# Expert layer of a small vision transformer: second products with 384 moving columns, three half-unit banks for the first ones, gates spread from DRAM

## The edit

The second products of a tile take the rounded weight and its rest as one moving operand of 384 columns, so that two of the three products of a tile become one matmul. The part with the rest goes into the right half of a bank, and each of the five tiles now has a bank of its own (0, 1, 6, 7, 2). At the end ScalarE copies the right halves to SBUF (corr), and GpSimd adds them to h; the last pair's second products stay at 192 columns. The first products use banks 3, 4 and 5 in turn, one for each half of 296 tokens, and are signalled and read by halves. The gates of the first pair are spread as before; the gates of all experts are also written to a DRAM scratch, and those of the later pairs are read back with one row spread over the partitions, by four transfers a pair, into two sets of three buffers. ScalarE reads the third unit's gated half earlier. Some semaphores are merged.

```diff
+        (corr,) = placed(r_att_raw, ("corr", [P, TILES, EMBED], F32))
...
-        (gate_bc,) = placed(r_att_w, ("gate_bc", [P, 4, TOKENS], F32))
+        (gate_bc,) = placed(r_att_w, ("gate_bc", [P, 2 * UNITS, TOKENS], F32))
...
+
+        def up_bank(unit, part, hf):
+
+            return ps[:, UP_BANKS[(4 * unit + 2 * part + hf) % len(UP_BANKS)], 0:HALF]
+
+        def two_sums(t):
+
+            return ps[0:rows_of(t), SUM_BANKS[t], 0:2 * EMBED]
+
+        def sums_of(k, part):
+
+            cols = slice(part * EMBED, (part + 1) * EMBED)
+            if k == 2:
+                return ps[0:LAST, SUM_BANKS[4], cols]
+            return ps[:, SUM_BANKS[2 * k]:SUM_BANKS[2 * k] + 2, cols]
+
+        def rows_pair(tensor, k):
+
+            return tensor[0:LAST, TILES - 1, :] if k == 2 else tensor[:, 2 * k:2 * k + 2, :]
...
+            gate_rows = v_dram.rearrange("t c -> (t c)")[0:EXPERTS1 * TOKENS].rearrange("(e t) -> e t", t=TOKENS)
+
+            def pair_gates_in(p):
+
+                for u, rows, expert in ((0, slice(0, P), 0), (1, slice(0, P), 1), (2, slice(0, REST), 0), (2, slice(REST, P), 1)):
+                    row = gate_rows[2 * p + expert:2 * p + expert + 1, :].broadcast_to([rows.stop - rows.start, TOKENS])
+                    sp.dma_start(gate_bc[rows, UNITS * (p % 2) + u, :], row).then_inc(gate_in[p % 2], 16)
+
+            sp.wait_ge(gt_rows, 2)
+            sp.dma_start(gate_rows, score_rows[:]).then_inc(gates_out, 16)
+            sp.wait_ge(gates_out, 16)
+            pair_gates_in(1)
             for p in range(RING, PAIRS + 1):
                 if p < PAIRS:
-                    sp.wait_ge(lin_done, UNITS * (p - RING + 1))
+                    sp.wait_ge(lin_done, 2 * UNITS * (p - RING + 1))
                     pair_up_in(p)
+                sp.wait_ge(hid1_ready, UNITS * (p - 2))
+                pair_gates_in(p - 1)
                 if p > RING:
                     sp.wait_ge(down1_done, UNITS * (p - RING))
                     pair_down_in(p - 1)
...
+            pool.wait_ge(y_ready, TILES)
+            for k in range(3):
+                pool.wait_ge(gt_rows, 2 + k + 1)
+                pool.tensor_tensor(rows_pair(h, k), rows_pair(h, k), rows_pair(corr, k), ALU.add).then_inc(y_ready, 1)
...
-                    mm(token_out(t), gate_t[:, t * P:t * P + rows_of(t)], b2, part == 0 and t % 2 == 0, False)
+                    mm(two_sums(t)[:, 0:EMBED], gate_t[:, t * P:t * P + rows_of(t)], b2, part == 0, False)
...
-            def broadcast_gate(p, expert, hf):
-
-                if p or expert or hf:
-                    pe.wait_ge(bc_ready, p * 4 + 2 * expert + hf)
-
-                pick = cut(cm_hi, MULT_AT, "pick") if p == 0 else pair_weights(p)[:, 0, UP1_N - 2:UP1_N]
+            def broadcast_gate(expert, hf):
+
+                if expert or hf:
+                    pe.wait_ge(bc_ready, 2 * expert + hf)
+                pick = cut(cm_hi, MULT_AT, "pick")
                 mm(ps[:, 7, 0:HALF], pick[:, expert:expert + 1].broadcast_to([P, P]), gate_t[:, hf * HALF:(hf + 1) * HALF],
                    True, True).then_inc(bc_done, 1)
...
-            def up1_unit(p, col, bank, signal, between=None):
+            def free_up_bank(unit, part, hf):
+
+                unit, at = divmod(4 * unit + 2 * part + hf - len(UP_BANKS), 4)
+                if unit >= 0:
+                    read = lin_read if at >= 2 else glu_ready if unit < 2 else act1_ready
+                    pe.wait_ge(read, 2 * unit + at % 2 + 1)
+
+            def up1_unit(unit, part, signal, between=None):
+                p, u = divmod(unit, UNITS)
+                col = part * UNITS + u
                 for hf in range(2):
                     if hf and between:
                         between()
-                    for k, (mov, ch, part) in enumerate(features(hf * HALF, HALF)):
+                    free_up_bank(unit, part, hf)
+                    for k, (mov, ch, w) in enumerate(features(hf * HALF, HALF)):
                         at = ch * 2 * UNITS * P + col * P
-                        last = mm(ps[:, bank + hf, 0:HALF], pair_weights(p)[:, part, at:at + P], mov, k == 0, k == 4)
-                last.then_inc(signal, 1)
+                        last = mm(up_bank(unit, part, hf), pair_weights(p)[:, w, at:at + P], mov, k == 0, k == 4)
+                    last.then_inc(signal, 1)
 
             def down1_unit(unit):
                 pe.wait_ge(hid1_lo_ready, unit + 1)
                 p, u = divmod(unit, UNITS)
                 slot, w, at = unit % (2 * UNITS), pair_weights(p), UP1_N + u * EMBED
-                down(hid1_hi[:, slot, :], hid1_lo[:, slot, :], w[:, 0, at:at + EMBED],
-                     w[:, 1, at:at + EMBED], False, False).then_inc(down1_done, 1)
+                for t in range(TILES):
+                    mm(two_sums(t), hid1_hi[:, slot, t * P:t * P + rows_of(t)], w[:, :, at:at + EMBED], False, False)
+                for t in range(TILES):
+                    last = mm(two_sums(t)[:, 0:EMBED], hid1_lo[:, slot, t * P:t * P + rows_of(t)], w[:, 0, at:at + EMBED],
+                              False, False)
+                    if unit == UNITS * (PAIRS - 1) - 1 and t % 2:
+                        last.then_inc(sums_done, 1)
+                last.then_inc(down1_done, 1)
...
             for unit in range(UNITS * PAIRS):
...
-                if unit:
-                    pe.wait_ge(glu_ready if unit <= 2 else act1_ready, unit)
-                up1_unit(p, u, 3, glu_done, (lambda: turn_scores(1, EXPERTS1, gate1_done)) if unit == 0 else None)
+                up1_unit(unit, 0, glu_done, (lambda: turn_scores(1, EXPERTS1, gate1_done)) if unit == 0 else None)
 
                 if unit == 2:
                     pe.wait_ge(gt_lo, 2)
-                    broadcast_gate(p, 0, 0)
-                elif u < 2 and unit >= 2:
-                    broadcast_gate(p, u, 0)
-                if unit:
-                    pe.wait_ge(lin_read, unit)
-                between = (lambda: broadcast_gate(0, 0, 1)) if unit == 2 else None
-                up1_unit(p, UNITS + u, 5, lin_done, between)
+                    broadcast_gate(0, 0)
+                elif unit == UNITS:
+                    broadcast_gate(1, 1)
+                between = (lambda: broadcast_gate(0, 1)) if unit == 2 else None
+                up1_unit(unit, 1, lin_done, between)
                 if unit == 1:
                     turn_gates()
                 elif unit == 2:
-                    broadcast_gate(p, 1, 0)
+                    broadcast_gate(1, 0)
+                elif unit == UNITS:
+                    pe.wait_ge(bc_ready, 4)
+                    pe.wait_ge(gt_rows, 2)
                     open_sums(0)
                     open_sums(1)
-                    broadcast_gate(p, 1, 1)
-                elif u < 2 and unit:
-                    broadcast_gate(p, u, 1)
                 if unit >= UNITS:
                     if u == 0:
                         pe.wait_ge(down1_lo, p)
                     down1_unit(unit - UNITS)
 
             pe.wait_ge(down1_lo, PAIRS)
-            down1_unit(UNITS * (PAIRS - 1))
-
+            pe.wait_ge(hid1_lo_ready, UNITS * (PAIRS - 1) + 1)
             w = pair_weights(PAIRS - 1)
+            for t in range(TILES):
+                if t % 2 == 0:
+                    pe.wait_ge(gt_rows, 2 + t // 2 + 1)
+                for stat, part in ((hid1_hi, 0), (hid1_hi, 1), (hid1_lo, 0)):
+                    last = mm(two_sums(t)[:, 0:EMBED], stat[:, UNITS, t * P:t * P + rows_of(t)],
+                              w[:, part, UP1_N:UP1_N + EMBED], False, False)
+            last.then_inc(down1_done, 1)
...
-            act.wait_ge(lin_done, 1)
-
-            act.activation(halves(lin[:, 0, :]), ps[:, 5:7, 0:HALF], ACT.Identity, bias=lin_b1[:, UNITS:UNITS + 1]).then_inc(lin_read, 1)
+            def linear(unit):
+                p, u = divmod(unit, UNITS)
+                at = UNITS + p * 2 * UNITS + u
+                for hf in range(2):
+                    act.wait_ge(lin_done, 2 * unit + hf + 1)
+                    if unit >= 2 and hf == 0:
+                        act.wait_ge(prod_ready, unit - 1)
+                    act.activation(lin[:, unit % 2, hf * HALF:(hf + 1) * HALF], up_bank(unit, 1, hf), ACT.Identity,
+                                   bias=lin_b1[:, at:at + 1]).then_inc(lin_read, 1)
+
+            linear(0)
...
-            def keep_gate(p, expert, hf):
-                act.wait_ge(bc_done, p * 4 + 2 * expert + hf + 1)
+            def gate_rows():
+                copy(score_rows[:, 0:4 * P], ps[0:EXPERTS1, 0, 0:4 * P]).then_inc(gt_rows, 1)
+                copy(score_rows[:, 4 * P:], ps[0:EXPERTS1, 1, 0:LAST]).then_inc(gt_rows, 1)
+
+            def keep_gate(expert, hf):
+                act.wait_ge(bc_done, 2 * expert + hf + 1)
                 cols, mix = slice(hf * HALF, (hf + 1) * HALF), slice(expert * REST, (expert + 1) * REST)
-                if hf == 0 and p:
```

(122 more changed lines are left out.)

## The program it belongs to

```python
t = xf * jax.lax.rsqrt(jnp.mean(xf * xf, axis=-1, keepdims=True) + EPS) * scale
g = t @ gate_w.T + gate_b
vals, idx = jax.lax.top_k(g, K)                     # K = 4 of E = 16
w = jax.nn.softmax(vals, axis=-1) / K
full_w = jnp.zeros((T, E), jnp.float32).at[jnp.arange(T)[:, None], idx].set(w)
h = jnp.einsum('th,ehf->tef', t, w1) + b1
h = _swiglu(h)                                      # min(glu, 7) * sigmoid(1.702 * glu) * (clip(lin) + 1)
y = jnp.einsum('tei,eih->teh', h, w2) + b2
out = jnp.einsum('teh,te->th', y, full_w) * K
return x + out
```

## The kernel as it stood

| | |
|---|---|
| Time, median of 3 runs (lowest to highest) | 324.92 us (324.06 to 325.20) |
| Profiled execution: its time, its span | 324.96 us, 323.2 us |
| Granted TensorE clock, mean | 0.993 |
| Busy: TensorE matmul, VectorE, ScalarE, GpSimd | 309.6, 223.1, 156.0, 117.6 us |
| Chain of waits: TensorE, VectorE, ScalarE | 80%, 10%, 4% of the span |
| ScalarE copy of 128x296 from PSUM | 412 ns, 64 of them |

### Profiler output for the unedited kernel

The page is one execution under the profiler, slowest core; times in us unless marked ns, Lnnn a source line. Parts: engine busy times, 40 slices in busy tenths (PEclk is TensorE's granted clock), DMA queues, the critical chain, the costliest instruction groups (busy, mean ns, idle before and its releaser), DMA issues.

```text
span 323.2 us, 6343 instructions
## 1 busy us (share of the span) xinstructions
PE 309.6 (96%) x2537; PEld 290.7 (90%) x2537; DVE 223.1 (69%) x481; ACT 156.0 (48%) x288; POOL 117.6 (36%) x134
## 2 busy tenths in 40 slices
PE   7989999989999999999899999879999999999995
PEld 7989988958999999997887798859999999999994
DVE  3678966686957786659745678665667777677665
ACT  5529922324222222212942324776676565757571
POOL 5061493836000917002654504004162836531000
PEclk9999999999999999999999999989999999999999
DMA  7999245011017070003037000050337072520001
GB/s 258 418 362 333 102 154 195 3 23 77 0 34 312 1 270 0 2 0 135 8 130 268 2 2 0 1 193 5 138 132 259 11 270 77 194 73 2 0 3 56
DMA packets 9101, 36.38 MB, mean 113 GB/s; under 512 B 928, under 2 KB 1648, under 8 KB 8432
## 3 DMA queue, kind: packets, MB, share of 16 engines
q1 hardware_dynamic: 5536, 21.03, 18.4%
q0 software_dynamic: 3536, 14.95, 13.0%
HBM read 35.52 MB, written 0.45 MB: 111 GB/s over the span
## 4 chain that ended last, share of the span: by engine, by line
PE 80%; DVE 10%; ACT 4%; issue 2%; DMA 1%; POOL 1%; SPq 0%; DVEq 0%; ACTq 0%
PE ps L573 76%; PE ps L706 2%; DMA w_raw<-in_w_embed 1%; DVE hid_lo L1161 1%; ACT gate_bc L964 1%; PE ps L737 1%; DVE hid L1161 1%; DVE prod L1557 1%; DVE stats L1173 1%; DVE n L1203 1%; ACT hid_hi L964 1%; DVE lin L1562 1%; POOL rstd L435 1%; DVE h L1161 1%; DVE h L1483 1%
## 5 line engine op out<-in xcount | busy, mean ns | idle before, releaser
L458 POOL TENSOR_TENSOR f<-f_raw,f 128x386 fp32r<-128x386 f32 (+2 forms) x76 | 76.3, 1032 | 65.3 <-DMA f<-in_ffn 54.1
L573 PE MATMUL ps<-x_hi,f 128*128 128x296 f32 x288 | 65.0, 307 | 3.4 <-ACT act L1106 2.2
L573 PE MATMUL ps<-x_rest,f 128*128 128x296 f32 x288 | 63.0, 300 | 0.0
L1161 DVE TENSOR_TENSOR hid_lo<-hid,hid_hi 128x592 fp32r<-128x592 f32 (+1 forms) x49 | 41.8, 856 | 29.4 <-ACT hid_hi L964 28.7
L573 PE MATMUL ps<-f,hid_hi 128*128 128x192 f32 (+1 forms) x480 | 60.4, 268 | 0.4 <-DVE hid_lo L1161 0.2
L573 PEld LDWEIGHTS ps<-f,hid_hi 128*128 128x128 f32 (+1 forms) x480 | 56.6, 183 | 0.9 <-DVE hid_lo L1161 0.5
L573 PEld LDWEIGHTS ps<-x_hi,f 128*128 128x128 f32 x288 | 46.4, 191 | 4.6 <-issue 3.3
L573 PEld LDWEIGHTS ps<-x_rest,f 128*128 128x128 f32 x288 | 47.2, 190 | 0.0
L573 PE MATMUL ps<-x_lo,f 128*128 128x296 f32 x144 | 43.3, 301 | 0.0
L1061 ACT ACTIVATE hid<-ps,cl 128x592 f32<-128x592 f32 x24 | 18.2, 756 | 49.5 <-PE ps L573 48.6
L964 ACT ACTIVATE gate_bc<-ps 128x296 f32<-128x296 f32 x64 | 24.7, 412 | 23.6 <-PE ps L573 23.4
(11 more groups left out here) (168 smaller groups left out, 527.3 us busy)
## 6 DMA issues: line engine op xcount, KB each, us to landing
f_raw<-in_ffn SPq DMA_DIRECT2D x8, 769.0 KB, 4.2
f<-in_ffn POOLq DMA_DIRECT2D x8, 769.0 KB, 6.0
f_raw<-in_ffn SPq DMA_DIRECT2D x4, 1344.0 KB, 6.0
f<-in_ffn POOLq DMA_DIRECT2D x4, 1344.0 KB, 7.6
f_raw<-in_ffn SPq DMA_DIRECT2D x8, 288.0 KB, 5.4
f<-in_ffn POOLq DMA_DIRECT2D x8, 288.0 KB, 5.8
px_raw<-in_x SPq DMA_DIRECT2D x6, 296.0 KB, 5.3
a_raw<-in_att SPq DMA_DIRECT2D x1, 1152.0 KB, 8.4
```

The costliest lines, as they stand in the source:

```text
L458: last = pool.tensor_tensor(lo[:, at:to], raw[:, at:to], hi[:, at:to].bitcast(F32), ALU.subtract)
L573: return pe.matmul(o, lhs, rhs, start=start, stop=stop, skip_group_check=True)
L1161: return dve.tensor_tensor(o, a, b, op)
```

## Measured

The edit saved 0.84% of the run time.

The median is 322.01 us (19 runs, 320.32 to 323.15) beside 325.1 us for the kernel before (19 runs, 323.19 to 326.49). The ratio is 0.9916, with a 95% interval of 0.9899 to 0.9934: the kernel is faster by 0.8%, 2.7 to 3.1 us, about half of what was forecast.

A forecast was written before the change was run, and what follows sets the result against it. TensorE was taken to set the pace in the gated units: 3.2 us and 3.6 us saved, less 0.5 us at the opening and half of 1.5 us at the end, net 5.6 us, giving 319.3 us (316.5 to 323.0).

The forecast's parts named there:

- 0.5 us for the banks: At the opening, three banks for four halves make TensorE wait earlier for the first units' readers: about 0.5 us lost.
- 3.2 us for the columns: Second products in the gated units: five of 384 columns replace ten of 192, saving 0.16 us a unit, 3.2 in twenty.
- 3.6 us for the gates: Gate broadcasts in the last layer's gated units: 26 products of 296 columns leave TensorE, saving 3.6 us.
- the other side: Slower kernel, 327 us: each long loop turn stops TensorE and the opening loses 3 us with lowered clock; slower given 0.11.
- The price of a product: Second products on TensorE: one 384-column product estimated at 0.178 us, scaled from 296 columns, so five take 0.89 us.
- this loop: In the units, hid_lo, clip, product, weighing on VectorE, then hid_hi on ScalarE limits the gain; one turn 4.96 us, others shorter.
- 6.8 forecast: In twenty gated units, TensorE's savings from second products and gate broadcasts together: 6.8 us.
- A delay of the gates at first use: The gates' way through DRAM ends near their first use; a delay there would be paid once, no size given.
- half of 1.5 us: At the end, three copies of rest sums precede a hid_hi on ScalarE: 1.5 us, half estimated on the path.

## Review

### Why the gain was half of the forecast

**The main cause.** The ring of three banks costs 4.1 us. With the second products put back to 192 columns and the freed bank given to the ring, the kernel took 317.79 us; with the same products and three banks 321.89 us (by the ratios to the kernel before the difference is 3.8 us); the change, three banks and 384 columns, 322.01 us. So gates from DRAM, reading by halves and the new order in the opening, with four banks, are worth 7 us against the kernel before; giving up the bank takes 4.1 us of them back; and the 384 columns, for which it was given up, add nothing measurable. The forecast had 0.5 us for the banks, 3.2 us for the columns and 3.6 us for the gates, so a part that gave twice its forecast hid most of what the other two lacked: that the kernel became faster at all is partly luck. In the change's profile the loss stands in the opening: 24.97 us, where the kernel before has 21.64 and the kernel with four banks 19.05.

**Where the opening goes.** TensorE's last half of the fourth unit shares a bank with the first half of the same unit. ScalarE reads that half behind the last copy of spread gates, VectorE's weighing and a hid_hi, so TensorE stands 3.09 us. Then the granted clock is 0.50, the 1.2 GHz level: from the end of the wait to the fifth unit pass 5.96 us, and 3.27 us in a run in which idle products kept the engine busy in the wait. The Trainium skill, in TensorE: Matmul & The Clock Gate, Part 1, says the same of the levels: an idle array runs at 1.2 GHz and a busy one at 2.4. The trace agrees, 0.50 granted behind the wait and 1.00 with the idle products. Less than that reaches the time: of the 19 runs of the change, the five with a mean clock of 0.986 to 0.989 took 322.3 us on average and the three with 0.997 to 1.000 321.1 us.

**The step that failed first: 0.5 us for the opening.** The prediction saw that three banks make TensorE wait for the first units' readers and put 0.5 us on it, without following the fourth unit's bank through ScalarE's order. A loss of 3 us with a lowered clock stood only in the sentence on the other side. Measured: +3.3 us. The waits for the first units' readers were near the estimate, 2.03 us in three waits where the kernel before has one of 0.93; the rest is the fourth unit's longer wait and the clock behind it. The trace of the kernel before already had such a stop in the fourth unit, 1.98 us for act and a granted clock of 0.57 between 216 and 220 us.

**The second: 3.2 us for the 384 columns.** The price of a product was right, 0.178 us estimated and 0.176 measured, and so was TensorE's own gain: 4.33 us from unit to unit with 192 columns, 4.14 with 384, 3.8 us in twenty units. Between the two kernels with three banks only 1.3 us of it shows in the units (85.06 to 83.75 us), and the rest of the span gives that back (opening 0.9 us, where the clock stayed low for longer in the profiled run of the change; end 0.4 us). The units could not follow: the loop hid_lo, clip, product, weighing, hid_hi takes 3.6 us in turns without GpSimd's rests and 3.9 to 5.6 us in turns with them. Over the thirteen turns up to TensorE's last wait for act the average is 4.45 us, above the 4.14 us that TensorE needs, so the loop set the pace and not TensorE. With GpSimd's rests left out of the pairs from the fourth on, the units fell from 83.75 to 81.45 us and every wait for act in them was gone. The prediction named this loop as the limit and then set it aside, at no cost, because other turns are shorter; it left out their average. The Trainium skill, in SBUF — State Buffer, Who interferes with whom, states that a VectorE instruction with two SBUF inputs contends with a GpSimd instruction that reads SBUF. The trace agrees: 776 ns for 592 columns without the rests, 926 to 961 ns with them on average, up to 1.43 us for a single one.

**Mending one limit uncovers the next.** With the fourth unit's half read first, the opening shrank by 4.2 us and the units grew by 3.1 us; the time fell by 1 us. A forecast that adds up the gains of stages, each by its own limit, overstates them here. With the half read first and without GpSimd's rests the time was 319.13 us, hardly better than without the rests alone (319.8 us); but there the gates' write to DRAM landed after 6.0 us instead of 2.7, beside a larger transfer of weights that the test itself brought in, and VectorE waited 2.97 us for the gates. What both mendings would give together stays open.

**What was right.** The units fell by 6.2 us against 6.8 forecast, the larger part by the gates: in the kernel with 192 columns and four banks they are 4.2 us shorter than before, where 3.6 us was forecast for the gates' products. A delay of the gates at first use, paid once, came as told: VectorE waits 1.84 us for them in the change, and no wait of TensorE follows it. The end was priced at half of 1.5 us and cost about 0.4 us: it takes 10.62 us with the three copies and 10.24 us in the kernel with three banks and 192 columns, which has none. TensorE waits 0.36 us for them.

**The other side.** It named a kernel of 327 us if the opening loses 3 us with a lowered clock and each long turn stops TensorE. The first came true, at 3.3 us. The second did so in part: ten turns in the units are longer than TensorE's 4.14 us, and TensorE waits for act three times, 1.29 us in all, as short turns make up for much of the long ones.

**What stays open.** Whether the 384 columns would pay with a fourth bank can't be tried in this layout: five tiles and three halves fill all eight banks. How much of the 4.1 us belongs to the opening alone was read from profiled runs (24.04 against 19.05 us), one for each kernel. The loop is the limit in the fastest kernel too: with four banks and 192 columns the chain of waits goes through the landing of the second pair's gates (VectorE waits 1.16 us for them) and then along the loop until 281.06 us, and no run tried that kernel without GpSimd's rests.

### What to carry to other kernels

A change that takes work off the busiest engine and pays with a buffer has to be priced at the fill of the pipeline first: follow each bank from its writer to its reader through the reader's own program order, as there the reader has the most other work ahead of it. Then measure the turns of the tightest loop across the other engines, at their slowest and on average, beside the new pace of the busy engine; if the average turn is longer, the saving won't arrive. Take the cheap part of such a change alone as well: here gates from DRAM and four banks, without the wide products, were 4 us better than the whole.

### What the runs showed of the hardware

At full clock a product of 192 columns starts 0.106 us after the one before it and one of 296 columns 0.136 us after, and five of 384 columns take 0.88 us where ten of 192 take 1.05 us: one product of twice the columns saves 16% of two.

A transfer of the gates to DRAM kept the next issue waiting 2.4 us, and 5.7 us in the two kernels that load weights by transfers of 1538 KB; the spreading of rows from there landed 3.3 to 7.1 us after its issue in the change. It is a way for data that is wanted some units later, not for the next unit.
